# Graph layer and mixture of experts: gated sums on TensorE, the lane chain after the last tile, 60 scatters behind the border

## The edit

TensorE forms the gated sum of a tile in PSUM with four matmuls, each by a diagonal matrix of one expert's gates, which ScalarE builds from the identity; VectorE adds x1 to the result. Twenty-one buffers (other tensors' space and five new ones) receive the read-back rows instead of eight, ten output buffers take the place of four, and gates are computed for 10 tiles at a time, one group ahead. The last batch and the lane chain come after all tiles; the pace is one batch per 6.06 tiles. Sixty of the 100 scatters are issued in the next block, ahead of its gathers, and eight gathers instead of four may be under way. Reading back starts when the gathers are done, since some buffers lie in their space. The scans of a batch have a drain between them. Renamed semaphores are left out.

```diff
-YR = 8
-AR = 4
-FT = 20
+SPARE = 5
+YR = SPARE + 16
+AR = 10
+FT = 10
+DG = 3
+CB = 8
+YG = 3
 FG = NT // FT
-AHEAD = 4
+AHEAD = 8
+ADS_EARLY = 40
...
-    t = int((b + 1) * 5.65) + 3
-    return t if t % 4 < 2 else t + 4 - t % 4
+    t = int((b + 1) * 6.06 + 5.5)
+    t = t if t % 4 < 2 else t + 4 - t % 4
+    return min(t, NT)
...
-                for t in range(NT):
+                for t in range(ADS_EARLY):
                     pool.wait_ge(s_hc, t + 2)
                     pool.indirect_dma_start(out=ad_rows, out_offset=bass.IndirectOffsetOnAxis(ap=start_i[:, t:t + 1], axis=0),
                                             in_=ad_all[:, t, :], in_offset=None).then_inc(s_ads, 16)
...
-            y_in = [arena[:, q * NE * D:(q + 1) * NE * D] for q in range(YR)]
-            x1_in = [hid[:].rearrange("p c n -> p (c n)")[:, q * D:(q + 1) * D] for q in range(YR)]
-            acc = [one(f"acc{q}", [NP, D]) for q in range(AR)]
+            spare_y = [one(f"spare_y{q}", [P, NE * D]) for q in range(SPARE)]
...
+            x1_in = cut(hid_f, YR, D)
+            y_in = ([a[:] for a in spare_y] + cut(arena, 8, NE * D) + cut(hid_f[:, YR * D:YR * D + 2 * NE * D], 2, NE * D)
+                    + [a[:] for a in y_sb] + cut(ad_f, 4, NE * D))
+            AT_PE, AT_AD = SPARE, YR - 4
+            assert len(y_in) == YR
+            acc = cut(nb_f[0][0:NP, :], 5, D) + cut(nb_f[1][0:NP, :], 5, D)
+            diag = [a.rearrange("p (e n) -> p e n", e=NE) for a in cut(nb_f[2][0:NP, :], DG, NE * NP)]
+            CMB = PS[4:8] + PS[2:4] + PS[0:2]
...
-            s_yl = [ev(f"s_yl{q}") for q in range(YR)]
+            s_yl = [ev(f"s_yl{q}") for q in range(YR // YG)]
+            loaded = lambda t: s_yl[t % YR // YG]
+            in_group = lambda t: 32 * sum(i % YR // YG == t % YR // YG for i in range(min(NT, (t // YR + 1) * YR)))
...
+            late = batches_after(NT)
+            assert len(late) == 1
...
-                sp.wait_ge(s_ads, 16 * NT)
-                sp.dma_start(ad[:], ad_rows[0:EF, :].rearrange("(p f) h -> p f h", p=P)).then_inc(s_adl, 16)
+
                 for t in range(NT):
                     sp.wait_ge(s_yc, t + 1)
                     sp.dma_start(y_rows[t], y_sb[t % 2][:]).then_inc(s_ys[t % 2], 16)
                     for b in batches_after(t - 2):
-                        sp.wait_ge(s_rec, b + 1)
-                        sp.dma_start(rec_rows[0:EF, :].rearrange("(p f) c -> p f c", p=P)[:, b * W:(b + 1) * W, :],
-                                     rec[b % 2][:]).then_inc(s_recs[b % 2], 16)
+                        store_records(sp, b)
+                    if t == 6:
+                        sp.wait_ge(s_ads, 16 * NT)
+                        sp.dma_start(ad[:], ad_rows[0:EF, :].rearrange("(p f) h -> p f h", p=P)).then_inc(s_adl, 16)
                     if t % 4 == 0 and t // 4 + 2 < NG:
                         load_group(t // 4 + 2)
 
...
-                sp.wait_ge(s_y, NT)
+                def load_own(k):
+                    if k:
+                        sp.wait_ge(s_own, 16 * k)
+                    if k >= 2:
+                        sp.wait_ge(s_gt, k - 1)
+                    sp.dma_start(own[k % 2][:], route_rows[k * FT * NP:(k + 1) * FT * NP, :].rearrange("(t p) c -> p t c", p=NP)).then_inc(s_own, 16)
+
+                def load_y(t):
+                    sp.dma_start(y_in[t % YR], y_rows[t]).then_inc(loaded(t), 16)
+
+                def load_x1(t):
+                    sp.dma_start(x1_in[t % YR], x1_rows[t]).then_inc(loaded(t), 16)
+
                 for u in range(2):
                     sp.wait_ge(s_ys[u], 16 * NT // 2)
+                for t in range(AT_PE):
+                    load_y(t)
+                sp.wait_ge(s_y, NT)
+                for q in range(AHEAD):
+                    sp.wait_ge(s_nb[q], NB * 16 * W // AHEAD)
+                load_own(0)
                 for t in range(YR):
-                    final_loads(t)
+                    if t == AT_AD:
+                        sp.wait_ge(s_ends, 1)
+                    if t == AT_PE:
+                        load_own(1)
+                    load_x1(t)
+                    if t >= AT_PE:
+                        load_y(t)
                 for t in range(YR, NT):
-                    final_loads(t)
-                for q in range(AR):
-                    sp.wait_ge(s_out[q], 32 * NT // AR)
+                    sp.wait_ge(s_acc, t - YR + 1)
+                    load_x1(t)
+                    load_y(t)
+                    if (t - YR) % FT == 0 and (t - YR) // FT + 2 < FG:
+                        load_own((t - YR) // FT + 2)
+                for q in range(AR // 2):
+                    sp.wait_ge(s_out[q], 64 * NT // AR)
 
...
+                for t in range(ADS_EARLY, NT):
+                    pool.indirect_dma_start(out=ad_rows, out_offset=bass.IndirectOffsetOnAxis(ap=start_i[:, t:t + 1], axis=0),
+                                            in_=ad_all[:, t, :], in_offset=None).then_inc(s_ads, 16)
...
                     k = t // FT
                     if t % FT == 0 and k >= 2:
-                        pool.wait_ge(s_mrg, k - 1)
+                        pool.wait_ge(s_gt, k - 1)
...
                     for k in range(20):
+                        if k:
+                            v.drain()
                         last = v.tensor_tensor_scan(out=to[:, :, k], data0=dd[:, 1, k // 5, :], data1=msg[:, :, k],
                                                     initial=rec[(b + 1) % 2][:, W - 1, k:k + 1] if b else 0.0, op0=ALU.mult, op1=ALU.add)
                     last.then_inc(s_rec, 1)
...
-                def combine(t):
+                    v.tensor_tensor(gate[:, k * FT:(k + 1) * FT, :], sx[:], along(m4[:], 4), ALU.mult).then_inc(s_gt, 1)
+                    v.drain()
+
+                def add_rows(t):
                     q = t % YR
-                    dve.wait_ge(s_yl[q], (t // YR + 1) * 32)
+                    dve.wait_ge(loaded(t), in_group(t))
+                    dve.wait_ge(s_cmb, t + 1)
                     if t >= AR:
-                        dve.wait_ge(s_out[t % AR], (t // AR) * 32)
-                    for e in range(NE):
-                        if e:
-                            v.drain()
-                        last = v.scalar_tensor_tensor(out=acc[t % AR][:], in0=y_in[q][0:NP, e * D:(e + 1) * D], scalar=gate[:, t, e:e + 1],
-                                                      in1=acc[t % AR][:] if e else x1_in[q][0:NP, :], op0=ALU.mult, op1=ALU.add)
-                    last.then_inc(s_acc, 1)
+                        dve.wait_ge(stored(t), (t // AR) * 64)
+                    v.tensor_tensor(acc[t % AR], CMB[t % CB][0:NP, 0:D], x1_in[q][0:NP, :], ALU.add).then_inc(s_acc, 1)
...
-                    for part, at in ((lane_ends, 1), (over_lanes, 2), (lane_sums, 3), (first_maxima, 4), (first_records, 5)):
-                        if t == LAST + at:
-                            part()
+                for b in late:
+                    scores(b)
+                    records(b)
+                lane_ends()
+                over_lanes()
+                lane_sums()
+                first_maxima()
+                first_records()
+                weigh(0)
                 for k in range(FG):
-                    weigh(k)
+                    if k + 1 < FG:
+                        weigh(k + 1)
                     for t in range(k * FT, (k + 1) * FT):
-                        combine(t)
+                        add_rows(t)
...
+                def store_out(t):
+                    act.wait_ge(s_acc, t + 1)
+                    for lo, hi in ((0, EVEN), (EVEN, NP)):
+                        act.dma_start(out[t * NP + lo:t * NP + hi, :], acc[t % AR][lo:hi, :]).then_inc(stored(t), 16)
...
-                    if g == LAST // 4:
-                        act.wait_ge(s_endd, 1)
-                        a(dc[:], dc[:], ACT.Exp).then_inc(s_ende, 1)
-                act.wait_ge(s_fixd, 1)
-                a(d4[:], d4[:], ACT.Exp).then_inc(s_fixe, 1)
+                for b in late:
+                    act.wait_ge(s_dif, b + 1)
+                    a(dd[:], dd[:], ACT.Exp).then_inc(s_ex, 1)
+                    store_records(act, b)
+                act.wait_ge(s_endd, 1)
+                a(dc[:], dc[:], ACT.Exp).then_inc(s_ende, 1)
+                act.wait_ge(s_endd, 2)
+                a(d4[:], d4[:], ACT.Exp).then_inc(s_ende, 1)
                 for k in range(FG):
                     act.wait_ge(s_resd, k + 1)
                     a(df[:], df[:], ACT.Exp).then_inc(s_rese, 1)
@@ -1573,9 +1626,17 @@
                     act.wait_ge(s_sx, k + 1)
                     a(sx[:], sx[:], ACT.Exp).then_inc(s_sxe, 1)
                     for t in range(k * FT, (k + 1) * FT):
-                        act.wait_ge(s_acc, t + 1)
-                        for lo, hi in ((0, EVEN), (EVEN, NP)):
-                            act.dma_start(out[t * NP + lo:t * NP + hi, :], acc[t % AR][lo:hi, :]).then_inc(s_out[t % AR], 16)
```

(104 more changed lines are left out.)

## The program it belongs to

```python
a_src, a_dst = (h * att_src).sum(-1), (h * att_dst).sum(-1)
e = leaky_relu(a_src[src] + a_dst[dst])
ee = exp(e - segment_max(e, dst)[dst])
alpha = ee / (segment_sum(ee, dst)[dst] + 1e-16)
agg = segment_sum(h[src] * alpha[:, :, None], dst) + b_gat
scores = layernorm(agg).reshape(M, HEADS, NUM_EXPERTS).mean(1)
topk_s, topk_i = top_k(scores, 2);  w = softmax(topk_s)
for ei in range(NUM_EXPERTS):
    g = where(topk_i == ei, w, 0.0).sum(-1)
    hh = gelu(x2 @ W1[ei] + b1[ei])
    out = out + g[..., None] * (hh @ W2[ei] + b2[ei])
result = x1 + out
```

## Baseline

| what | us |
|---|---|
| time, median of 3 (range) | 5719.68 (5717.57 to 5721.55) |
| the profiled execution: its time, its span | 5711.28, 5709.5 |
| TensorE busy over the span | 3535.2 (62%) |
| VectorE busy | 2053.6 (36%) |
| ScalarE busy | 826.9 (14%) |
| GpSimd busy | 2882.9 (50%) |
| scatters before the border, first and last start | 2799.6, 2979.0 |
| gated additions of the last stretch (L1518), 400 of them, busy | 145.5 + 47.9 |

### One profiled run, no edit

The page is one execution under the profiler, slowest core; times in us unless marked ns, Lnnn a source line. Parts: engine busy times, 40 slices in busy tenths (PEclk is TensorE's granted clock), DMA queues, the critical chain, the costliest instruction groups (busy, mean ns, idle before and its releaser), DMA issues. The chain is left out here.

```text
span 5709.5 us, 47749 instructions
## 1 busy us (share of the span) xinstructions
PE 3535.2 (62%) x12938; PEld 2307.1 (40%) x12938; DVE 2053.6 (36%) x4751; ACT 826.9 (14%) x2082; POOL 2882.9 (50%) x3009
## 2 busy tenths in 40 slices
PE   0148888888857777777533388557475666669400
PEld 0135555555545555555322155234243444436200
DVE  8844544444445444444220021111111111203278
ACT  6001111111101111111000011111111111112100
POOL 3346666666666666666647522653534444440420
PEclk6569989998978888888766598778687888779755
DMA  5124444444445556555321111111111111111287
GB/s 182 64 79 114 114 113 112 114 113 111 112 115 144 159 152 155 151 150 153 99 47 32 26 47 46 33 32 47 32 48 31 49 38 41 42 37 59 81 251 261
DMA packets 381374, 540.09 MB, mean 95 GB/s; under 512 B 120314, under 2 KB 297818, under 8 KB 381143
## 3 DMA queue, kind: packets, MB, share of 16 engines
q0 software_dynamic: 119136, 234.44, 18.2%
q1 hardware_dynamic: 246735, 291.79, 15.9%
q10 hardware_dynamic: 15400, 12.81, 0.7%
HBM read 392.03 MB, written 146.74 MB: 94 GB/s over the span
## 5 line engine op out<-in xcount | busy, mean ns | idle before, releaser
L797 POOL DMA_INDIRECT rows<-xn_rows,gsrc x1664 | 1577.5, 948 | 897.4 <-issue 456.0
L1268 POOL DMA_INDIRECT nb<-route_rows,idx x1024 | 999.5, 976 | 1081.6 <-DVE msg L1343 766.6
L1025 PE MATMUL PS<-rows,oh 128*128 128x257 f32 x3328 | 941.5, 435 | 406.4 <-issue 288.6
L1597 PE MATMUL PS<-arena,hid 128*125 128x256 f32 x3200 | 774.5, 401 | 544.7 <-ACT hid L1558 313.6
L1589 PE MATMUL PS<-x2g,arena 128*128 128x500 f32 x1600 | 754.7, 631 | 290.8 <-issue 175.2
L1025 PEld LDWEIGHTS PS<-rows,oh 128*128 128x128 f32 x3328 | 705.7, 219 | 564.4 <-issue 357.9
L1597 PEld LDWEIGHTS PS<-arena,hid 128*125 128x125 f32 x3200 | 634.1, 199 | 702.0 <-issue 578.7
L1532 DVE TENSOR_TENSOR y_sb<-PS,b_b 125x512 f32<-125x512 f32 x200 | 128.7, 685 | 2003.3 <-PE PS L1597 1467.7
L1589 PEld LDWEIGHTS PS<-x2g,arena 128*128 128x128 f32 x1600 | 319.3, 203 | 704.9 <-issue 567.6
L1558 ACT ACTIVATE hid<-PS,b_sb 128x500 f32<-128x500 f32 x400 | 270.1, 677 | 1547.2 <-PE PS L1589 778.9
L1097 PE MATMUL PS<-own_w,p_t 128*125 128x512 f32 x400 | 229.0, 656 | 108.6 <-issue 67.0
(11 more groups left out here) (300 smaller groups left out, 3249.0 us busy)
## 6 DMA issues: line engine op xcount, KB each, us to landing
y_rows<-y_sb SPq DMA_DIRECT2D x100, 512.0 KB
arena<-y_rows SPq DMA_DIRECT2D x100, 512.0 KB
rows<-xn_rows,gsrc POOLq DMA_INDIRECT x1664
nb<-route_rows,idx POOLq DMA_INDIRECT x1024
sum_rows<-kept SPq DMA_DIRECT2D x104, 128.5 KB
x_rows<-x SPq DMA_DIRECT2D x100, 128.0 KB
hid<-x_rows SPq DMA_DIRECT2D x100, 128.0 KB
m_in<-sum_rows SPq DMA_DIRECT2D x100, 125.5 KB
```

The lines of the kernel that those rows point to most:

```text
L797: pool.indirect_dma_start(out=rows[w][h][:, q, 0:D], out_offset=None, in_=xn_rows, in_offset=bass.IndirectOffsetOnAxis(ap=gsrc[:, s * HU + ...
L1025: last = mm(SUM[:, 0:D + 1], oh[w][h][:, q, :], rows[w][h][:, q, :], start=h == 0 and q == 0, stop=h == 1 and q == HU - 1)
L1268: pool.indirect_dma_start(out=nb[b % NBUF][:, c, :], out_offset=None, in_=route_rows, in_offset=bass.IndirectOffsetOnAxis(ap=idx[:, b * W ...
L1597: last = mm(Y[j % 2][e // 2][0:NP, (e % 2) * D:(e % 2 + 1) * D], hid[:, 4 * e + k, j * NP:(j + 1) * NP], w2_sb[:, e, k, :], start=k == 0, ...
```

## Measured

Run time went up by 1.2%.

The changed kernel takes 5787.3 us (median; 5771.96 to 5800.68) against 5718.63 us: the ratio is 1.0122, with a 95% interval of 1.0104 to 1.0139. It is slower by about 69 us. The profiled execution took 5778.45 us, with a span of 5776.7 us.

What follows compares the result with a forecast made beforehand. Bounds: TensorE starved beside GpSimd's transfers, then VectorE in the last stretch. Scatters near zero, tiles 10 us less, last stretch 377 us against 363: about where it was, 5725 us, range 5665 to 5785.

Steps and rivals of the forecast that it cites:

- The scatters over the border: Moving 60 scatters (75 us) behind the border brings it forward some 60 us and lengthens the starved stretch behind it equally: near zero.
- The tile stage: Stretch of matmuls plus most of GpSimd's transfer time; forecast perhaps 10 us shorter.
- fewer waits for landings: In the tile stage, together with no lane chain between tiles, claimed to give perhaps 10 us back.
- The last stretch: From the last tile to the end, bound by VectorE before; forecast 377 us against 363 with additions on TensorE.
- first gates: Behind the last tile: lane chain delays first weighing to about 45 us instead of 25, then 12 us more in the sum.
- the 2.2 us per tile on ScalarE: Last stretch: four diagonals (about 0.30 us each) and two store issues (0.43 us each) per tile, 22 us per group of ten.
- The slow way: Last stretch: diagonals and TensorE at its lower clock take 2.8 us per tile, ending near 5780 us; slower had chance 0.42.
- The fast way: Last stretch: a store's issue costs ScalarE next to nothing, a group takes about 27 us, total 5670 us; faster had chance 0.42.

## Looking back

### Why the prediction was wrong

The forecast was 5725 us, about no change; measured were 5787.3 us, beyond the range's upper end of 5785.

**Main cause.** Two edits that look like details cost more than the large ones bring. First, the drains between the twenty scans of a batch: put alone into the kernel before, they cost 65 us (ratio 1.0122 to the kernel before on the same chip, as are all ratios here); taken out of the changed kernel, they lower its ratio from 1.0183 or 1.0197 (two chips; the first with four gathers under way instead of eight, which changes nothing) to 1.0063. Second, ScalarE builds all ten tiles' diagonals before it serves the next group's weighing: with the three functions moved between the diagonals the ratio falls from the same 1.0183 or 1.0197 to 1.0072, and 100 gated sums take 282 us instead of 334 us. With both undone the changed kernel is 0.4% faster than the kernel before (ratio 0.9963). On the chip of the result, the traces put 24 us of the 67 into the tile stage and 40 us into the stretch behind the last tile; the drains were not run alone there, and probably cost less than 65 us there, since the changed kernel's tile stage is 39 us longer on the chip where they were run alone.

**The scatters over the border: near zero. Right.** The border came 72 us earlier (2917 us instead of 2989.5 us; forecast: 60), and the 60 scatters behind it took that back: the block's first gather starts at 2995.2 us instead of 2991.5 us.

**The tile stage: 10 us less, by fewer waits for landings and no lane chain among the tiles. Wrong, and this is the step that failed first.** It became 23.8 us longer. What acted was an edit to which the prediction gave no term, the drains. VectorE is idle for most of the tile stage, so 3.7 us more per batch on it would cost little by themselves. But the scans had made GpSimd's third gather last 3.34 us, and the drains let it through in 1.05 us. TensorE, which crawls beside gathers, then begins to crawl some 7 to 8 us earlier in each burst: 88 matmuls instead of 110 while 64 gathers run, 13 times over. Without drains, but with the gathers released behind the scans so that nothing holds them, most of that loss is there again (ratio 1.0125 against 1.0063).

The savings that were forecast are small at most. With the drains in both kernels on one chip, the changed kernel gets from the first scatter to the last tile in 2612 us and the kernel before in 2619 us; without drains it takes 2550 and 2553 us against 2547 us, but on different chips. Fewer waits for landings gave nothing that shows: with four gathers under way again the ratio is 1.0183, against 1.0197. The lane chain and the old pace put back among the tiles lengthened the tile stage by 21 to 26 us and brought the first gates forward by 39 us, so that the late chain and the new pace won in the tiles somewhat over half of what they lost behind them.

**The last stretch: 377 us instead of 363. The mechanism was right, the size was not.** It took 402 us. The steps: first gates 57 us behind the last tile by the forecast, 69 us measured. Of these 12 us the drains of the last batch's scans are 5: without drains they came 63 to 64 us behind the last tile, in three runs. The rest was not taken apart; the forecast named no price for the lane chain's two DMA steps, on whose landings the trace has waits of 4.9 and 4.8 us. Then 320 us by the forecast and 334 us measured, 33 us for a group of ten against 32. The forecast said that ScalarE reaches the next group's functions only behind its diagonals, and VectorE's wait for it is there with 123 us. But the 2.2 us per tile on ScalarE were put together wrongly: four diagonals at 0.30 us and two issues at 0.43 us add up to 2.06 us, and they do not add up on the engine. The stores' issues (0.32 to 0.43 us) run beside the diagonals and cost ScalarE next to nothing; where nothing longer stops it, a tile takes 1.73 us, about the 1.75 us forecast for TensorE's eight matmuls. What made it 26 us for ten tiles in the timeline are stops: ScalarE waited 69.4 us in all for TensorE, and single stops of 3 to 7 us stand in every group.

**The two ways out.** The slow way in the forecast, 5780 us by 2.8 us per tile on ScalarE and TensorE, had nearly the time but not the reason: the gated sums took 33 us for a group, and a third of the loss lies in the tiles. The fast way, 5670 us with 27 us for a group, asked only that a store's issue be cheap for ScalarE. It was, and the group still took 33 us, because of those stops and of the functions behind the diagonals. A group of 28 us came about by another order on ScalarE, and there the DMA engines are nearly full (0.86 to 1.00 of a group's window), which suggests, without a run that shows it, that little is left below it.

**Where the gain of the gated sums on TensorE went.** VectorE's additions fell from 193.4 us to 36.6 us busy. The gain turned into a wait: 123.1 us of VectorE for ScalarE, and 97.6 us of TensorE for VectorE.

### What to carry to other kernels

When work moves to another engine, write down that engine's whole order and look for the item that the old engine still waits for: here three short functions stood behind 40 diagonals, and moving them gave back 52 us. Give every edit of a diff a term in the sum, drains included, even on an engine that is idle: an idle engine can be what holds another one back, and the hold can be worth more than the time it takes. Before crediting a removed wait, look at how long it was in the trace.

### What the runs showed of the hardware

- Drains between short scans on VectorE, 19 per batch, lengthened twenty scans from 5.3 to 9.0 us, and cost the kernel 65 us, most of it by way of GpSimd's gathers, though VectorE was not the bottleneck.
- TensorE keeps its full pace for about the first 20 us of a burst of gathers, or 30 us when a gather was held by the scans, then falls to 8 matmuls in 20 us while the DMA engines are busy for only 0.11 of the time. The Trainium skill (Runtime: NRT & Kernel Launch, on instruction fetch) says that each engine's sequencer fetches its instructions over a DMA queue of its own, and that this is mostly hidden. What the crawl waits for is named by no row here ("issue"). The trace of the kernel before speaks against this fetching, without ruling it out: from 3500 to 5180 us, with twelve bursts, the queues marked "instruction" moved 19 packets (0.16 MB).
- The unchanged kernels differ between chips: the kernel before took 5718.6, 5745.3 and 5742.5 us on three, and the changed one 5787.3 and 5848.2 us, and of those 61 us the tile stage has 39 (2379 and 2418 us) and the part ahead of the first scatter 24 (2799 and 2823 us). Without drains the tile stages lie together (2355 us on the first chip, 2354 and 2359 us on the others), so that the chips seem to differ in what the drains cost.
- ScalarE's store issues took 0.32 to 0.43 us each and ran beside its diagonals in the timeline: four diagonals and two issues took 1.3 us together.
